# Mean and squares of the feed-forward norm: four full-width matmuls at two places, or two side-by-side pairs at one place

**Trace summary.** One profiled execution on the slowest core, in us unless ns is written; L12 is line 12 of the kernel. 1 busy time (PEld: TensorE's weight loads), 2 busy tenths in 40 slices (PEclk: granted clock), 3 DMA queues, 4 the chain that ended last, 5 costly groups with the idle time before them and its releaser, 6 DMA issues.

```text
span 883.4 us, 12590 instructions; the slowest of 8 cores (878.9 to 883.4 us)
## 1 busy us (share of the span) xinstructions
PE 851.9 (96%) x4206; PEld 387.7 (44%) x4289; DVE 425.1 (48%) x634; ACT 265.9 (30%) x415; POOL 273.5 (31%) x223
## 2 busy tenths in 40 slices
PE   3999979999999999999999999999999999999998
PEld 1444434444444444444444444444444444444443
DVE  4355214223412656636636645772665566362175
ACT  2787311431111523321422322143141233212200
POOL 2556530000000481362444246044344413610000
PEclk9999989999999999999999999999999999999999
DMA  8999996058052002142022214204201321120102
GB/s 254 303 338 340 324 253 106 0 96 141 4 143 96 0 1 49 49 144 49 1 96 97 49 48 143 49 25 144 66 6 72 120 49 49 48 49 23 74 1 96
DMA packets 22223, 88.19 MB, mean 100 GB/s; under 512 B 3232, under 2 KB 11152, under 8 KB 16144
## 3 DMA queue, kind: packets, MB, share of 16 engines
q1 hardware_dynamic: 20432, 76.33, 26.4%
q0 software_dynamic: 1728, 11.04, 7.4%
HBM read 81.51 MB, written 16.89 MB: 111 GB/s over the span
## 4 chain that ended last, share of the span: by engine, by line
PE 85%; DMA 12%; issue 1%; POOL 1%; SPq 1%; DVE 0%; POOLq 0%; DVEq 0%
PE pb L534 25%; PE pb L498 25%; PE pb L398 17%; PE pb L567 11%; DMA AhI<-xT 5%; DMA AhI<-WQ 2%; DMA AhI<-U 2%; DMA AhI<-WOT 2%; PE pb L553 2%; PE pb L514 1%; DMA woutb<-woutT 1%; PE pb L508 1%; PE pb L580 1%; PE pb L574 1%; SPq L1088 0%
## 5 line engine op out<-in xcount | busy, mean ns | idle before, releaser
L1050 ACT ACTIVATE hsb<-pb,r1bS 128x512 bf16<-128x512 f32 x128 | 87.9, 687 | 288.6 <-PE pb L498 286.6
L534 PE MATMUL pb<-yn,AvFI 128*128 128x512 bf16 x507 | 120.4, 379 | 0.3
L534 PE MATMUL pb<-yn,R1Tb 128*128 128x512 bf16 x496 | 119.0, 379 | 0.9
L498 PE MATMUL pb<-yn,AhF 128*128 128x512 bf16 x500 | 116.6, 379 | 0.6
L498 PE MATMUL pb<-yn,AhI 128*128 128x512 bf16 x499 | 113.4, 379 | 1.1 <-issue 0.6
L807 DVE TENSOR_TENSOR_SCAN cumS<-onesCol,carry,pb 128x512 f32<-128x512 f32 x56 | 71.7, 1279 | 78.6 <-PE pb L534 78.5
L567 PE MATMUL pb<-P,UO 128*128 128x512 bf16 x438 | 98.3, 379 | 0.5
L1229 POOL TENSOR_TENSOR yn<-ybuf,accM 128x512 bf16<-128x512 f32 x56 | 68.9, 1267 | 80.1 <-ACT accM L1069 73.8
L878 DVE TENSOR_TENSOR ybuf<-ybuf,pb 128x512 f32<-128x512 f32 x60 | 37.2, 682 | 90.2 <-PE pb L574 85.7
L1233 POOL TENSOR_TENSOR yn<-yn,ssb 128x512 bf16<-128x512 bf16 x56 | 62.9, 1162 | 44.9 <-ACT ssb L1036 44.9
L498 PEld LDWEIGHTS pb<-yn,AhF 128*128 128x128 bf16 x512 | 50.1, 98 | 60.4
(11 more groups left out here) (192 smaller groups left out, 895.1 us busy)
## 6 DMA issues: line engine op xcount, KB each, us to landing
ybuf<-xT SPq DMA_DIRECT2D x8, 2048.0 KB, 8.3
outT<-ybuf SPq DMA_DIRECT2D x28, 512.0 KB, 2.7
P<-wts_by_expert SPq DMA_DIRECT2D x14, 512.0 KB, 6.6
AvFI<-xT SPq DMA_DIRECT2D x6, 1024.0 KB, 13.6
AhF<-xT SPq DMA_DIRECT2D x6, 1024.0 KB, 17.2
AhI<-xT SPq DMA_DIRECT2D x4, 1024.0 KB, 21.6
AvFI<-R1T SPq DMA_DIRECT2D x4, 1024.0 KB, 17.0
AhI<-U SPq DMA_DIRECT2D x2, 1024.0 KB, 16.7
```

The lines of the kernel that those rows point to most:

```text
L498: i = e.matmul(bank[n % 2], w[:, c * D + jc * 128:c * D + (jc + 1) * 128], rch(yn[s % 2], c), start=(c == 0), stop=(c == NCH - 1))
L534: i = e.matmul(bank[k], w[:, c * KR + (kc % 4) * 128:c * KR + (kc % 4 + 1) * 128], rch(yn[s % 2], c), start=(c == 0), stop=(c == NCH - 1))
L1050: e.activation(hsb[n % 8], bank[n % 2], AF.Gelu, bias=r1bS[:, k % 8:k % 8 + 1]).then_inc(S["gelu"], 1)
```

**Starting point.**

| what | before |
|---|---|
| median of 3 runs | 883.57 us (883.18 to 884.11) |
| the profiled execution, its own time | 885.02 us |
| its span, slowest core (core 2) | 883.4 us |
| spans of the 8 cores | 878.9 to 883.4 us |
| TensorE (PE) busy | 851.9 us, 96% |
| VectorE, ScalarE, GpSimd busy | 425.1, 265.9, 273.5 us |
| PE busy in 418 to 493 us (one tile) | 74.51 of 75.00 us, granted clock 1.00 |
| GpSimd busy in the same stretch | 29.46 us |

**Task.**

```python
x = x + attn(layernorm(x))          # x: (8, 4096, 1024)
x = x + ffn(layernorm(x))

def layernorm(x, eps=1e-5):
    m = mean(x, -1); v = var(x, -1)
    return (x - m) / sqrt(v + eps)

def ffn(x):                          # two branches, forward and inverse
    h = gelu(Q @ router_w1.T); w = softmax(h @ router_w2.T)       # router
    out = einsum((Q V) * cumsum(K W, tokens) * w, U) / n_valid    # branch
```

**Modification.** For tiles 1 to 7 the mean and the squares are made at one place, behind jc 5. Each matmul uses 64 columns of its constant: the mean goes to partitions 0 to 63 of bank 7 and the squares to partitions 64 to 127, in the order mean-hi, squares-hi, mean-lo, squares-lo, at column positions 0 and 64. ScalarE's square of the mean and its copy move from behind its jc 3 GELU to behind its jc 5 GELU; the copy and the reciprocal deviation, which all 128 partitions need, are now made in two instructions of 64 partitions each. VectorE's variance and ScalarE's logarithm cover 64 partitions. TensorE no longer waits for the copy between mean and squares.

```diff
@@ tensor_program
-        def mean(s):
+        def mean_and_squares(s):
             e.wait_ge(S["splitM"], s)
+            e.wait_ge(S["splitS"], s)
             e.wait_ge(S["var"], s)
-            e.matmul(bank[7], negid, hiM, start=True, stop=False)
-            e.matmul(bank[7], negid, loM, start=False, stop=True).then_inc(S["negm"], 1)
-
-        def squares(s):
-            e.wait_ge(S["splitS"], s)
-            e.wait_ge(S["negm_sb"], s)
-            e.matmul(bank[7], invd, hiS, start=True, stop=False)
-            e.matmul(bank[7], invd, loS, start=False, stop=True).then_inc(S["msq"], 1)
+            if s >= 2:
+                e.wait_ge(S["negm_sb"], 2 * (s - 1))
+            e.matmul(bank[7][0:64, :], negid[:, 0:64], hiM, start=True, stop=False, tile_position=(0, 0))
+            e.matmul(bank[7][64:128, :], invd[:, 0:64], hiS, start=True, stop=False, tile_position=(0, 64))
+            e.matmul(bank[7][0:64, :], negid[:, 0:64], loM, start=False, stop=True,
+                     tile_position=(0, 0)).then_inc(S["negm"], 1)
+            e.matmul(bank[7][64:128, :], invd[:, 0:64], loS, start=False, stop=True,
+                     tile_position=(0, 64)).then_inc(S["msq"], 1)
...
-                    if more and jc == 3:
-                        mean(s + 1)
                     if more and jc == 5:
-                        squares(s + 1)
+                        mean_and_squares(s + 1)
@@ vector_program, variance
-            e.tensor_sub(varb, bank[7], m2b).then_inc(S["var"], 1)
+            e.tensor_sub(varb[64:128, :], bank[7][64:128, :], m2b[64:128, :]).then_inc(S["var"], 1)
@@ scalar_program
         def mean_square(s):
             e.wait_ge(S["negm"], s + 1)
-            e.activation(m2b, bank[6 if s == 0 else 7], AF.Square).then_inc(S["m2"], 1)
+            if s == 0:
+                e.activation(m2b, bank[6], AF.Square).then_inc(S["m2"], 1)
+            else:
+                e.activation(m2b[64:128, :], bank[7][0:64, :], AF.Square).then_inc(S["m2"], 1)
         def scale(s):
+            rows = slice(0, 128) if s == 0 else slice(64, 128)
...
-            e.activation(m2b, varb, AF.Ln, bias=epsB).then_inc(S["ln"], 1)
+            e.activation(m2b[rows, :], varb[rows, :], AF.Ln, bias=epsB[rows, :]).then_inc(S["ln"], 1)
...
-            e.activation(ssb0, m2b, AF.Exp, scale=-0.5).then_inc(S["rstd"], 1)
+            if s == 0:
+                e.activation(ssb0, m2b, AF.Exp, scale=-0.5).then_inc(S["rstd"], 1)
+            else:
+                for dst in (slice(0, 64), slice(64, 128)):
+                    e.activation(ssb0[dst, :], m2b[64:128, :], AF.Exp, scale=-0.5).then_inc(S["rstd"], 1)
...
-                if more and jc == 3:
+                if more and jc == 5:
                     mean_square(s + 1)
-                    e.activation(accM, bank[7], AF.Copy).then_inc(S["negm_sb"], 1)
+                    for dst in (slice(0, 64), slice(64, 128)):
+                        e.activation(accM[dst, :], bank[7][0:64, :], AF.Copy).then_inc(S["negm_sb"], 1)
@@ gpsimd_program
-            e.wait_ge(S["negm_sb"], s)
+            e.wait_ge(S["negm_sb"], 2 * s)
...
-            e.wait_ge(S["rstd"], s + 1)
+            e.wait_ge(S["rstd"], 2 * s + 1)
```

**Effect.** Change in run time: +0.55%.

The changed kernel takes 888.8 us (887.29 to 889.75) against 883.75 us: the ratio is 1.0055, 95% interval 1.0043 to 1.0067. It is slower by about 4.9 us, where 882.1 us was forecast. All ratios, and the times of the experiments, are of executions in which neither die ran at a lower clock.

The account below looks back on a forecast made before the run. TensorE was taken to bound the feed-forward tiles, busy 74.51 of 75.00 us; replacing 0.86 us of matmuls by about 0.65 saves about 0.21 a tile, 1.5 us over 7 tiles, giving 882.1 us, range 881.1 to 883.5.

Parts of the forecast that it names:

- what TensorE itself saves: Feed-forward tiles: four full-width matmuls (0.86 us) give way to about 0.65 us, saving about 0.21 a tile, 1.5 over 7.
- two pairs with two switches of shape: TensorE's new place for mean and squares: two pairs 0.43 us, plus 0.11 entering and 0.11 returning, about 0.65 us.
- halves that don't overlap: Rival in TensorE's pairs: four matmuls and two switches take 1.08 us a tile, time rises 1.5 to 885.1; slower 0.07.
- some 11 us remain, so TensorE should not wait: GpSimd's moved centring and normalising: ends near 481.6, against tile 3's start at 493.16, so TensorE should not wait.
- the forecast end of the run, 481.6: GpSimd's normalising: centring starts near 462.7, after pairs and three ScalarE passes; two passes of 9.83 and 9.00 us follow.

**Why the prediction was wrong.**

**The main cause.** The change moved GpSimd's normalising multiplies onto VectorE's softmax tail. There the instruction that scales 128x8 values, 0.17 us before, took 1.2 or 4.6 us while the multiplies ran. In 29 of 56 tiles (8 cores, 7 tiles) it waited until GpSimd's whole run of eight multiplies had ended, VectorE's scans came late, TensorE found no free bank, and the tile took 75.86 us in place of 74.66. The worst cores had 6 and 7 such tiles, so 7.4 and 8.5 us were lost there (1.2 each) against 1.5 us gained; the kernel lost only 4.9 us, since the slowest core before was another one. With the operands of that tail put into PSUM, and all else of the change kept, the hold-ups were gone and the kernel took 0.9985 of the time before; with the mean made late but no pairs at all it took 1.0047. So the move of the mean made the loss, and the pairs made a gain.

**Right: what TensorE itself saves.** The prediction said that two pairs with two switches of shape take 0.65 us in place of 0.86, 0.21 a tile. Measured: the tile went from 74.86 to 74.66 us wherever no hold-up came, and over the run without hold-ups 0.15% were gained, 1.3 us of the 1.5 forecast. The way it named in which the time could rise, halves that don't overlap, did not happen: each pair took the time of one matmul.

**Wrong: "some 11 us remain, so TensorE should not wait".** The step asked when the moved GpSimd work has to be ready, and answered rightly: the multiplies of tile 2 end at 482.47 on the slowest core, 11.5 us before the next tile starts at 494.00. It did not ask what else runs while the work stands in its new place. Moved work can reach the critical path in two ways, through its consumers and through what it gets in the way of; the second was put at nothing without a reason, and here it cost 1.20 us in each tile with a long hold-up.

**How much VectorE can be late.** Before the change VectorE's next scan started 0.91 us after the scale did (477.98 against 477.07). A short hold-up made that 3.44 us and cost TensorE nothing. A long one put the scan 4.43 us late (4.60 less 0.17) and cost 1.20; with the mean late and no pairs it was 3.94 us (4.11 less 0.17) and cost 0.71. Worked out either way, the first 3.2 us were free: that is the slack that VectorE has in this place.

**The rows could have said so.** Before the change, in tile 0, the multiplies followed the centring without a gap, as they do everywhere after it. The timeline of the kernel before, core 2, GpSimd and VectorE:

```profile
319.19 8.99 POOL L1233 TENSOR_TENSOR yn<-yn,ssb 128x512 bf16<-128x512 bf16 x8
```

```profile
327.03 0.20 DVE L843 RECIPROCAL sumM<-sumM 128x8 f32<-128x8 f32 x1
327.34 0.86 DVE L845 TENSOR_TENSOR smxQ<-nvinvS,sumM 128x8 f32<-128x8 f32 x1
328.31 0.22 DVE L847 TENSOR_TENSOR wts<-wts,smxQ 128x64 bf16<-128x64 bf16 x1
```

The scale took 0.86 us there, five times the 0.17 of the other tiles, and ended at 328.20, with GpSimd's run at 328.18. It met only the last 0.84 us of it, and cost nothing. In tile 2 the run ended 0.12 us after the scale had started, in tiles 1 and 3 to 6 0.15 us before it; the forecast end of the run, 481.6 in place of 477.19, moved it by 4.4 us and so put the scale into its middle.

**What is held up and what is not.** In the traces the instructions that suffer have two inputs in SBUF (scale and product), or are the copy of the weights from SBUF to SBUF. Those with one SBUF input beside a PSUM input (the product with the branch, 0.69 us) or with one SBUF input alone (row sum, 0.21, and reciprocal, 0.20) ran inside the same run of multiplies at their usual times. So did a copy of 128x1 fp32 values between SBUF tiles (0.15 us), so not every copy suffers; the one that did has 128x256 bf16 values. The Trainium skill, page "SBUF — State Buffer", section "Who interferes with whom", says that a VectorE instruction with two SBUF inputs contends with a GpSimd instruction that reads SBUF, since its second input comes through the shared read interface; the run with the tail in PSUM agrees, 0.17 us in place of 4.6. The section "SBUF: two separate sides" of that page of the Trainium skill says that whichever of the two starts first has the shared ports for the whole instruction, and the other blocks. That fits the hold-ups of 1.2 us, about one multiply of 1.13; by that alone no hold-up would be longer than one multiply, and the measured 4.6 us, as long as four of them, goes beyond it.

**Open.** Why the scale gets in after one multiply in some tiles and after the last in others. It starts 4.42 to 4.46 us into the run in both kinds, so the traces don't tell them apart. No run tried to change it.

**What to carry to other kernels.**

Before work of GpSimd is moved, list what VectorE runs at the new place, and look for instructions with two SBUF inputs or larger copies between SBUF tiles; the slack of the moved work's consumer says nothing about them. A tiny instruction whose time is five times its usual one in a single tile is a warning, even where it costs nothing. Where the overlap can't be avoided, try one operand in PSUM: here it took the small instructions out of the conflict.

**What the runs showed of the hardware.**

- A VectorE instruction of 0.17 us can be held up for a whole run of GpSimd instructions: 4.6 us over four of them, ending with the last, in 29 of 56 tiles. GpSimd paid nothing that matters: the run of eight took 8.98 to 9.02 us with the hold-up of either kind and 8.99 to 9.02 before the change.
- Two discrete outcomes come from the same start, 4.42 to 4.46 us into the run: 1.2 us, ending with the fifth of the eight multiplies, or 4.6 us, ending with the eighth. So one kernel's cores differ by up to 7 us in the same stretch (521.6 to 528.7), and the slowest core sets the time.
- A pair of matmuls of 64 columns each took the time of one, 0.21 us, as in the attention stage (0.22). The change of shape took 0.11 us on entering (a first pair of 0.33) and 0.11 on leaving (3.56 us for the next sixteen matmuls, 3.45 elsewhere).
